# A decoder layer with its small steps placed anew and the late routing kept partly in PSUM

### What is the reference?

```python
out = softmax(q @ k.T * scale + pos) @ v          # 16 heads, 8 sequences
x = layernorm(x + out @ proj_w.T + proj_b)
x = layernorm(x + cross_attention(x, ctx))        # causal, 16 heads
scores = sigmoid(x @ router_w.T)                  # 64 experts in 8 groups
sfc = scores + correction_bias
group_scores = top_k(sfc.reshape(T, 8, 8), 2).sum(-1)
masked = where(group in top_k(group_scores, 4), sfc, 0)
tidx = top_k(masked, 8)
tw = take(scores, tidx); tw = tw / (tw.sum(-1) + 1e-20) * 2.5
routed = sum_e combine[:, e] * (square(relu(x @ up_w[e])) @ down_w[e])
y = layernorm(x + routed + square(relu(x @ shared_up_w)) @ shared_down_w)
```

### What was edited?

The small steps after a block are placed anew, on all engines. On TensorE the turn of the outputs, the projection, and the transposes of tokens come earlier in their step, and the banks change places: tokens are transposed into bank BX, queries and logits are computed in bank BM. ScalarE gathers a block's outputs one step earlier, but behind the copy of the probabilities, copies the turned outputs in the step before the one in which TensorE's program has them (TURNED is 8, TURN is 9), and copies tokens and queries at the front of the step. The log of the variance moves one step ahead. The transposes of root weights get a bank of their own order (bank 4 the first time).

The routing has 15 parts in place of 14. For sequences 4 to 7 the pairs follow one another, from steps 69 and 80, the weights are turned in step 91, and most of the intermediate tiles are slices of the PSUM banks BN and BX, so that each step has one operand in PSUM; for sequences 0 to 3 the tiles stay in SBUF. The sum of each group's best two is made by a reduction in place of an addition.

```diff
...
 LD = 4
 STEPS = MOE0 + 2 * CH + LD
 R = LD + 1
-PARTS = 14
-GATHERED, BACK, TURN, PROJ, LOG, TOKENS, USE = 7, 8, 9, 10, 11, 12, 13
-BATCHES = [(range(0, 2), 1.25), (range(2, 4), 2.5), (range(4, 6), 1.2), (range(6, 8), 1.2)]
+PARTS = 15
+GATHERED, BACK, TURN, TURNED, PROJ, LOG, NORM, TOKENS, USE = 6, 8, 9, 8, 10, 10, 11, 12, 13
+BATCHES = [(range(0, 2), 1.35), (range(2, 4), 2.7), (range(4, 6), 1.4), (range(6, 8), 1.4)]
 ROUTE0 = [NG * (NB + seqs[-1]) + USE + 1 for seqs, _ in BATCHES]
-ROUTE0[3] += 3
+ROUTE0[2] = NG * (2 * NB - 1) + TURN + 1
+ROUTE0[3] = ROUTE0[2] + int((PARTS - 2) / BATCHES[2][1]) + 2
 def part_step(q, part):
...
     B, rest = divmod(s - offset, NG)
     return B if rest == 0 and 0 <= B < 2 * NB else None
-def issued(s, offset):
-    return max(0, min((s - offset) // NG + 1, 2 * NB))
 REPS = 4
...
         def bank_of(task):
             return ps[PREP_BANKS[TASKS.index(task) % len(PREP_BANKS)]]
+        def first_root_tiles(q):
+            seqs = BATCHES[q][0]
+            if q < 2:
+                at = slice(seqs[0] % HB, seqs[0] % HB + len(seqs))
+                return root0[:, at, :], root_inv[:, at, :]
+            at = 2 * len(seqs) * E * (q - 2)
+            return tuple(ps[BX][:, at + n * len(seqs) * E:at + (n + 1) * len(seqs) * E]
+                         .rearrange("p (n e) -> p n e", e=E) for n in range(2))
+        def routing_tiles(q):
+            seqs = BATCHES[q][0]
+            size = len(seqs)
+            at = slice(seqs[0] % HB, seqs[0] % HB + size)
+            if q < 2:
+                return (r_one[:, at, :], score[:, at, :], weight[:, at, :], erep[:, at, :], root_inv[:, at, :],
+                        gtop[:, at, :], grep[:, at, :], gkeep[:, at, :], wsum[:, at])
+            bank, small = ps[BN], 3 * size * E
+            wide = [bank[:, n * size * E:(n + 1) * size * E].rearrange("p (n e) -> p n e", e=E) for n in range(3)]
+            narrow = [bank[:, small + a * size:small + (a + n) * size].rearrange("p (n e) -> p n e", e=n)
+                      for a, n in ((0, 8), (8, 16), (24, EG))]
+            return (wide[0], wide[1], wide[2], wide[0], wide[0], *narrow, bank[:, small + 32 * size:small + 33 * size])
         @block.sync
         def _(sp):
...
                                             probs_t[:, U % 3, h4 * L:(h4 + 1) * L], start=True, stop=True)
                 last.then_inc(pv_done, 1)
+            def read_tokens(B):
+                pe.wait_ge(qc_out, B + 1) if B < NB else pe.wait_ge(logit_exp, B - NB + 1)
             def back(B):
                 pe.wait_ge(ot_out, B + 1)
                 if B >= 1:
                     pe.wait_ge(on_ready, B)
+                if B >= 2:
+                    read_tokens(B - 2)
                 for g in range(NG):
                     last = nc.tensor.transpose(ps[BM][:, g * 128:(g + 1) * 128], o_t[:, B % 2, g * 128:(g + 1) * 128],
                                                ident[:, :])
...
             def turn_outputs(B):
                 pe.wait_ge(on_ready, B + 1)
                 if B >= 1:
-                    pe.wait_ge(xt_out, B)
-                if NG * B + TURN > CT[0]:
-                    pe.wait_ge(ct_out, 1)
+                    pe.wait_ge(ont_out, B)
                 nc.tensor.transpose(ps[BN][:, 0:128], o_norm[:, B % 2, :], ident[:, :]).then_inc(ont_ready, 1)
-            def read_tokens(B):
-                pe.wait_ge(qc_out, B + 1) if B < NB else pe.wait_ge(logit_exp, B - NB + 1)
             def output_projection(B):
                 pe.wait_ge(ont_out, B + 1)
                 if B >= 1:
                     pe.wait_ge(mom_ready, B)
                 if B >= 1:
-                    read_tokens(B - 1)
+                    pe.wait_ge(xt_out, B)
                 w = w_t[:, 3, :] if B < NB else wc_t[:, 3, :]
                 nc.tensor.matmul(ps[BX][:, 0:D], on_t[:, B % 2, :], w, start=True, stop=True)\
                     .then_inc(proj_ready, 1)
...
             def turn_tokens(B):
                 pe.wait_ge(x_norm, B + 1)
                 src = (x1_tok if B < NB else x2_tok)[:, B % NB, :]
-                pe.wait_ge(ont_out, B + 1)
-                if NG * B + TOKENS > CT[0]:
-                    pe.wait_ge(ct_out, 1)
-                nc.tensor.transpose(ps[BN][:, 0:D], src, ident[:, :]).then_inc(xt_ready, 1)
+                pe.wait_ge(mom_ready, B + 1)
+                nc.tensor.transpose(ps[BX][:, 0:D], src, ident[:, :]).then_inc(xt_ready, 1)
             def use_tokens(B):
                 b = B % NB
                 pe.wait_ge(xt_out, B + 1)
-                pe.wait_ge(mom_ready, B + 1)
+                pe.wait_ge(on_ready, min(B + 2, 2 * NB))
+                if B >= 1:
+                    read_tokens(B - 1)
                 if B < NB:
-                    nc.tensor.matmul(ps[BX][:, 0:L], wc_t[:, 0, :], x1_t[:, b % 2, :], start=True, stop=True)\
+                    nc.tensor.matmul(ps[BM][:, 0:L], wc_t[:, 0, :], x1_t[:, b % 2, :], start=True, stop=True)\
                         .then_inc(q_ready, 1)
                 else:
-                    nc.tensor.matmul(ps[BX][:, 0:E], x2_t[:, b * L:(b + 1) * L], rw_t[:, :],
+                    nc.tensor.matmul(ps[BM][:, 0:E], x2_t[:, b * L:(b + 1) * L], rw_t[:, :],
                                      start=True, stop=True).then_inc(logit_ready, 1)
             def turn_weights(f):
                 pe.wait_ge(root_ready, 2 * (f + 1))
-                pe.wait_ge(ont_out, issued(CT[f], TURN))
-                pe.wait_ge(xt_out, issued(CT[f], TOKENS))
+                if f == 0:
+                    pe.wait_ge(exp_done, STAGES - 2)
+                else:
+                    pe.wait_ge(ont_out, 2 * NB)
                 for n in range(HB):
-                    last = nc.tensor.transpose(ps[BN][0:E, n * L:(n + 1) * L], root[:, n, :], ident[:, :])
+                    last = nc.tensor.transpose(ps[(4, BN)[f]][0:E, n * L:(n + 1) * L], root[:, n, :], ident[:, :])
                 last.then_inc(ct_ready, 1)
             def expert_up(k):
...
                 pe.wait_ge(y_out_t, f + 1)
                 if f == 0:
                     pe.wait_ge(on_ready, 2 * NB)
+                    read_tokens(2 * NB - 1)
                 else:
                     pe.wait_ge(ymom_ready, 1)
                 for n in range(HB):
...
                     expert_up(k)
                 if at_step(s, BACK) is not None:
                     back(at_step(s, BACK))
+                if at_step(s, TURN) is not None:
+                    turn_outputs(at_step(s, TURN))
                 if at_step(s, PROJ) is not None:
                     output_projection(at_step(s, PROJ))
+                if 0 <= s - LT < STAGES:
+                    transpose_probs(s - LT)
+                if at_step(s, TOKENS) is not None:
+                    turn_tokens(at_step(s, TOKENS))
                 if at_step(s, USE) is not None:
                     use_tokens(at_step(s, USE))
-                if 0 <= s - LT < STAGES:
-                    transpose_probs(s - LT)
-                if at_step(s, TURN) is not None:
-                    turn_outputs(at_step(s, TURN))
-                if at_step(s, TOKENS) is not None:
-                    turn_tokens(at_step(s, TOKENS))
                 if 0 <= s - LV < STAGES and (s - LV) % 2 == 1:
                     values_of(s - LV - 1)
                     values_of(s - LV)
...
                     act.wait_ge(task_done, len(TASKS))
                 dst = x1_t[:, b % 2, :] if B < NB else x2_t[:, b * L:(b + 1) * L]
                 if B >= NB:
-                    nc.scalar.copy(x2_hi[:, b * L:(b + 1) * L], ps[BN][:, 0:D])
-                nc.scalar.copy(dst, ps[BN][:, 0:D]).then_inc(xt_out, 1)
+                    nc.scalar.copy(x2_hi[:, b * L:(b + 1) * L], ps[BX][:, 0:D])
+                nc.scalar.copy(dst, ps[BX][:, 0:D]).then_inc(xt_out, 1)
             def queries_out(B):
                 b = B % NB
...
                     act.wait_ge(q_ready, b + 1)
                     if b == 0:
                         act.wait_ge(q_split, 1)
-                    nc.scalar.copy(q_t[:, b * L:(b + 1) * L], ps[BX][:, 0:L]).then_inc(qc_out, 1)
+                    nc.scalar.copy(q_t[:, b * L:(b + 1) * L], ps[BM][:, 0:L]).then_inc(qc_out, 1)
                 else:
                     act.wait_ge(logit_ready, b + 1)
                     if b in (HB, HB + 2):
                         act.wait_ge(exp_read, (b - HB) // 2 + 1)
-                    nc.scalar.activation(r_exp[:, b % HB, :], ps[BX][:, 0:E], ACT.Exp, scale=-1.0)\
+                    nc.scalar.activation(r_exp[:, b % HB, :], ps[BM][:, 0:E], ACT.Exp, scale=-1.0)\
                         .then_inc(logit_exp, 1)
             def weights_out(f):
...
                 if f == 0:
                     for n in range(2):
                         act.wait_ge(qc_kept[n], 16 * 2 * (NB // 2))
-                nc.scalar.copy(root_t[:, f * HT:(f + 1) * HT], ps[BN][0:E, :]).then_inc(ct_out, 1)
```

(120 more changed lines are left out.)

### What did one profiled run look like?

One profiled execution on the slowest core, in us unless ns is written; L12 is line 12 of the kernel. 1 busy time (PEld: TensorE's weight loads), 2 busy tenths in 40 slices (PEclk: granted clock), 3 DMA queues, 4 the chain that ended last, 5 costly groups with the idle time before them and its releaser, 6 DMA issues.

```text
span 304.9 us, 6019 instructions
## 1 busy us (share of the span) xinstructions
PE 266.0 (87%) x1912; PEld 204.5 (67%) x1912; DVE 211.8 (69%) x556; ACT 218.7 (72%) x593; POOL 140.9 (46%) x135
## 2 busy tenths in 40 slices
PE   4989999999999988989685979799677999999990
PEld 3689996777777766656353654476456888878860
DVE  2698736787777777678889937598994456854524
ACT  7453634888888889998786666665866888698861
POOL 4036006000000197546440004565796898699980
PEclk9999999999999999999999679999997999999996
DMA  6627401966232336856500006553663754497301
GB/s 120 164 97 319 123 17 53 204 221 215 71 91 86 88 77 140 206 165 168 167 2 0 3 17 159 142 145 107 161 184 88 202 142 148 132 231 195 91 0 34
DMA packets 52243, 37.94 MB, mean 124 GB/s; under 512 B 15794, under 2 KB 43124, under 8 KB 52212
## 3 DMA queue, kind: packets, MB, share of 16 engines
q1 hardware_dynamic: 52212, 37.57, 45.3%
HBM read 30.48 MB, written 7.08 MB: 123 GB/s over the span
## 4 chain that ended last, share of the span: by engine, by line
PE 57%; DVE 12%; issue 10%; ACT 9%; POOL 8%; DMA 1%; POOLq 1%; ACTq 0%; DVEq 0%; SPq 0%
PE bank L697 18%; PE bank L681 9%; POOL unit_lo L608 8%; PE bank L732 7%; PE bank L742 5%; PE bank L714 4%; ACT probs L957 3%; PE bank L720 2%; PE bank L630 2%; PE bank L776 2%; PE bank L625 1%; DVE scaled L1315 1%; PE bank L637 1%; ACT on_t L978 1%; DVE probs_t L1191 1%
## 5 line engine op out<-in xcount | busy, mean ns | idle before, releaser
L608 POOL TENSOR_TENSOR unit_lo<-unit,unit_hi 128x512 fp32r<-128x512 f32 x68 | 87.1, 1296 | 49.9 <-ACT unit_hi L1048 47.5
L957 ACT ACTIVATE probs<-bank,neg_max 128x128 f32<-128x128 f32 x256 | 72.0, 394 | 10.1 <-DVE neg_max L1184 9.9
L1315 DVE SCALAR_TENSOR_TENSOR scaled<-bank,roots 128x512 f32<-128x512 f32 x64 | 43.6, 687 | 29.5 <-PE bank L697 24.9
L1047 ACT ACTIVATE unit<-scaled 128x512 f32<-128x512 f32 x68 | 42.8, 629 | 27.6 <-DVE scaled L1315 25.9
L1184 DVE TENSOR_REDUCE neg_max<-bank 128x4 f32<-128x512 f32 x64 | 43.9, 687 | 18.3 <-PE bank L720 16.7
L732 PE MATMUL bank<-ident,probs 128*128 128x128 f32 x256 | 40.4, 282 | 3.9 <-ACT probs_t L966 2.1
L1048 ACT ACTIVATE unit_hi<-scaled 128x512 fp32r<-128x512 f32 x68 | 41.9, 617 | 0.0
L732 PEld LDWEIGHTS bank<-ident,probs 128*128 128x128 f32 x256 | 29.6, 146 | 10.6 <-ACT probs L957 4.6
L720 PE MATMUL bank<-k_bd,q_stk 128*128 128x512 f32 x64 | 34.7, 542 | 0.0
L697 PE MATMUL bank<-unit_hi,w_hi 128*128 128x512 f32 x64 | 26.3, 411 | 3.9 <-POOL unit_lo L608 3.9
L681 PE MATMUL bank<-spread,rel_t 128*128 128x128 f32 x256 | 28.9, 275 | 0.0
(11 more groups left out here) (178 smaller groups left out, 477.6 us busy)
## 6 DMA issues: line engine op xcount, KB each, us to landing
roots<-root_dram SPq DMA_DIRECT2D x60, 256.0 KB, 4.3
q_stk<-q_dram SPq DMA_DIRECT2D x16, 128.0 KB, 2.9
k_bd<-k_dram SPq DMA_DIRECT2D x32, 64.0 KB, 2.4
incoming<-in_L_ffn_up_w SPq DMA_DIRECT2D x4, 512.0 KB, 4.7
q_stk<-qc_dram SPq DMA_DIRECT2D x16, 128.0 KB, 3.3
k_bd<-kc_dram SPq DMA_DIRECT2D x32, 64.0 KB, 2.6
incoming<-in_L_ffn_down_w SPq DMA_DIRECT2D x4, 512.0 KB, 4.1
k_dram<-k_hi SPq DMA_DIRECT2D x2, 512.0 KB, 3.4
```

Of the source, the lines that this page charges most:

```text
L608: nc.gpsimd.tensor_tensor(unit_lo[:, k % R], unit[:, k % 3], unit_hi[:, k % R], ALU.subtract).then_inc(lo_ready, 1)
L957: last = nc.scalar.activation(probs[:, U % 3, h4 * L:(h4 + 1) * L], ps[BS[U % 3]][:, h4 * L:(h4 + 1) * L], ACT.Exp, bias=neg_max[:, U % 4, ...
L1047: nc.scalar.activation(unit[:, k % 3], scaled[:, k % 3], ACT.Square)
L1315: ins = nc.vector.scalar_tensor_tensor(scaled[:, k % 3], h, 0.0, roots[:, n % ROOT_RING, c % ROOTS], ALU.max, ALU.mult)
```

### What were the times without the change?

| | |
|---|---|
| median of three runs (lowest to highest) | 306.14 us (304.37 to 307.34) |
| time of the profiled execution | 306.64 us |
| its span in the profile | 304.9 us |
| PE busy | 266.0 us, 87% |
| DVE busy | 211.8 us, 69% |
| ACT busy | 218.7 us, 72% |
| POOL busy | 140.9 us, 46% |

### Faster or slower?

Faster: a run takes 2.6% less time than it did.

The changed kernel takes 298.14 us (median of four runs, 296.97 to 299.01), against 306.3 us for the kernel before in the same session (median of four, 304.37 to 307.34). The ratio is 0.9738 with a 95% interval of 0.9693 to 0.9782. The profiled execution took 299.01 us, its span 297.2 us.

A forecast was written before the change was run, and what follows sets the result against it. TensorE was taken to set the pace in the experts' first third, and ScalarE to leave little room in self-attention and early cross-attention. 306.1 us less 4.5 (routing) less 3 (attention) gave about 298.5 us, range 291 to 307 us.

The forecast's parts named there:

- The routing term: Experts' first third, 210 to 240 us: with one operand per routing step in PSUM, about 4.5 of TensorE's 6.6 us idle go.
- What the clock adds: Experts' first third: what remains of TensorE's 6.6 us idle after 4.5 us go is waiting for the clock and first units.
- GpSimd is no longer held up: Routing beside the experts: with one operand of each step in PSUM, GpSimd is freed too; no separate size given.
- The attention term: Attention: earlier projection, log and token copies put slack before TensorE's 6.4 us of waits for normalised tokens, giving back 3 us.
- The way to the other side: Attention: ScalarE held 0.9 us by turned outputs in 16 blocks adds 14 us, about 312 us; slower by over 1%: 0.15.
- The later pair: Routing's last pair, starting at step 80 and turned in step 91: still well ahead of the experts' second half.
- the forecast's short duration: Routing steps of sequences 4 to 7: 128x128 elements take 0.29 us, not 1.44 us, with one operand in PSUM.

### Why was the prediction right, and where it was not?

The forecast was 298.5 us, in a range of 291 to 307 us, faster by over 1% with a chance of 0.70. Measured were 298.14 us and a ratio of 0.9738. The total is right, but partly by chance: of its two terms one (3 us for the attention) is not there, and the other (4.5 us for the routing) was sized 3 us too small, so the errors cancel.

**The main cause: VectorE's routing of sequences 4 to 7 no longer stretches beside GpSimd.** VectorE's list is full while the routing stands beside the experts (14.3 of 15 us busy from 210 to 225 us before), and TensorE waits for what comes from it. With the tiles put back in SBUF and all else as changed, nine groups of routing steps took 8.3 us more, the routing list 38.5 us in place of 31.6 us, and the kernel 307.61 us, a ratio of 1.0044 to the kernel before. With the new routing alone and the small steps placed as before, the kernel took 298.96 us, a ratio of 0.9720. So the operand in PSUM carries the gain: without it none is left, and with it the routing needs no new placement of the small steps. Whether it also needs the 15 parts and the new steps of the pairs was not tried; alone these bring nothing. With the tiles in SBUF but GpSimd's step cut from 1.30 to 0.32 us, by leaving out seven eighths of its columns, the routing steps were short again (281 ns in place of about 940 ns for two of the groups of 128x128) and the kernel took 297.08 us, a ratio of 0.9635. This shows that the stretching comes from the two engines working at once. The page "SBUF — State Buffer" of the Trainium skill says, in "SBUF: two separate sides", that VectorE and GpSimd share one pair of ports, that VectorE uses it for an instruction with two inputs in SBUF (against a GpSimd instruction that reads SBUF) or in a mode that takes both ports, and that whichever engine starts first holds it for its whole instruction while the other waits. By that rule the trace agrees: a step over 128x128 elements, 0.29 us where nothing holds it, took up to 1.44 us, less than itself and one whole step of GpSimd (1.30 us), and a step that reads a bank kept its time.

**The routing term: right in kind, 4.5 us forecast, 7.5 us measured.** The prediction took 4.5 of the 6.6 us that TensorE stood idle from 210 to 240 us. With the routing alone changed the time fell by 7.5 us (306.48 less 298.96). The term left out the idle time of 195 to 210 us (2.0 us), which belongs to the same stretch: over the three windows TensorE's idle time fell from 8.6 us to 3.0 us with the routing alone changed (5.7 us less) and to 2.2 us in the changed kernel (6.4 us less). So more of the waiting went than was forecast.

What the clock adds is less certain. The prediction counted it as something that stays. From 225 to 240 us the granted clock rose from 0.89 to 1.00, which over 15 us is at most 1.7 us; but in the changed kernel 180 to 195 us fell from 0.98 to 0.92, and with the routing alone 195 to 210 us fell from 1.00 to 0.89, so the lower clock partly moved. In that last profile the score products also took 2.5 us less than before, which was not isolated. Where the wait is long, the clock's share can be seen. With the tiles in SBUF, TensorE was busy for 0.68 us of 230 to 235 us, and from 235 to 240 us the granted clock was 0.52, close to the lower of the two levels (1.2 of 2.4 GHz). Against the changed kernel TensorE was idle 6.0 us more from 195 to 240 us, and 225 to 240 us ran at 0.77 in place of 1.00, at most 3.5 us: together at most 9.5 us, about what the medians differ by (307.61 and 298.14 us).

**"GpSimd is no longer held up": true only through its inputs.** Its step took 1.30 us before and after (medians 1296 and 1297 ns), and its idle time before that step fell from 47.5 to 39.4 us because ScalarE's squares, which follow VectorE's list, came earlier. From 195 to 240 us TensorE's waits for GpSimd's low parts, 2.9 us before, are gone. That VectorE's own length is what costs was shown by adding to it: 13 copies of a PSUM bank, 8.9 us in all, none of which stretched, brought the changed kernel to 308.41 us, a ratio of 1.0018 to the kernel before, and TensorE waited 2.4 us for the low parts again.

**The attention term: wrong, 3 us forecast, none measured.** This is the step that failed: TensorE's waits for normalised tokens (6.4 us in four waits) were taken as time that an earlier projection and earlier copies give back. With the placement alone the kernel took 305.59 us, a ratio of 0.9983 (0.9947 to 1.0019), a gain of 1.6 us at most, and the score products stretched over 123.9 us, before 123.4 us. The waits for tokens, queries and logits did fall, from 11.2 to 2.4 us, but those for ScalarE's copies of the probabilities rose from 2.1 to 15.5 us. Putting ScalarE's copies of tokens and queries back behind that copy moved a quarter of it, and left the time at 299.10 us. The prediction took room from the window of 150 to 165 us, in which no engine was full; TensorE did more there after the change (12.5 us in place of 11.0) and less in the next window (69 matrix products in place of 86), so the work moved and the stretch took as long: a window in which nothing is full is not yet time to be had. Which resource sets the pace of each attention step was not isolated further. The window of 165 to 180 us of the kernel before (us, busy us of PE, PEld, DVE, ACT, POOL, granted clock, DMA share, GB/s):

```profile
165.00:180.00 15.00, 11.61 (x86) 7.77 (x87) 11.82 (x61) 10.97 (x40) 0.00 (x0) 0.68 0.01 2
```

and 150 to 180 us of the changed kernel:

```profile
150.00:165.00 15.00, 12.52 (x128) 8.86 (x128) 13.48 (x58) 14.26 (x52) 5.11 (x6) 1.00 0.13 38
165.00:180.00 15.00, 7.49 (x69) 5.19 (x69) 13.82 (x66) 10.13 (x36) 0.00 (x0) 0.96 0.01 2
```

**The way to the other side: its wait came, its price did not.** The prediction feared that ScalarE, asked for the turned outputs before its exponentials, would be held 0.9 us in each of 16 blocks, and put 312 us on it. No row stood behind the 0.9 us; and 312 is the whole forecast of 298.5 us and 14 us, though the text speaks of the routing's gain alone, which would give about 316 us. The changed kernel shows the wait at that size; waits of ScalarE from 50 to 195 us:

```profile
ACT on_t L1001 <- PE bank L788: 14.1, 15, 1.9
...
ACT probs L980 <- DVE neg_max L1208: 4.9, 5, 1.6
```

and in the same view of the kernel before:

```profile
ACT probs L957 <- DVE neg_max L1184: 9.9, 14, 2.6
ACT probs_t L966 <- PE bank L732: 8.2, 14, 1.1
ACT x_t L1002 <- PE bank L786: 2.5, 6, 0.8
```

The 14.1 us of 15 waits (0.94 us each) took the place of waits for the maxima (9.9 down to 4.9 us) and for the transposed probabilities (8.2 us before, 0.8 us after), and the attention took as long as before. The size of the wait was met by luck; what the prediction had wrong is that it would come on top.

**The later pair was in time.** The weights of sequences 4 to 7 are turned two steps later than before, and TensorE waited 1.2 us for them, before 2.7 us.

### What carries over to other kernels?

Where VectorE's list is full and GpSimd works beside it, compare each small step's duration with the same form elsewhere in the trace: steps with all tensors in SBUF that take 0.5 to 1.4 us where 0.17 to 0.29 us is seen elsewhere may be had back by placing one operand of each in PSUM, if they are products, sums of two tiles, comparisons, scalings or copies, the forms that stretched here. Their excess, added up over the stretch in which another engine waits, is a first size of the gain: here 8.3 us of excess against 9.5 us of kernel time, the clock included. A named wait is no gain until the engine behind it is shown to have room: here 11.2 us of waits of TensorE became 2.4 us, and 13.4 us others took their place.

### What did the runs show of the hardware?

- Small steps stretch as well. A step over 128x2 elements took a mean of 876 ns beside GpSimd and 148 ns with its source in PSUM; a copy of 128x8 elements 624 and 166 ns.
- Not every step with tiles in SBUF stretches. Replacements of matched values over 128x64 elements (209 and 218 ns), sums along a row (286 and 300 ns) and the reciprocal (954 and 966 ns) took about the same with tiles in SBUF as with PSUM, GpSimd busy in both. The maxima of eight within the groups have their tiles in SBUF in the changed kernel too, so not every step of its routing has an operand in PSUM; they took 153 and 154 ns in the same two kernels.
- The reciprocal of 128x128 elements takes 0.95 to 0.97 us in every place, while products and sums of two tiles of that size take 0.29 us; the forecast's short duration doesn't hold for it.
- An operand in PSUM costs little. The same step (adding one) over 128x128 elements, undisturbed, took 243 ns from SBUF to SBUF and 284 ns from SBUF into a bank; the other forms above took 9 to 14 ns more. The page "VectorE: DVE Perf Modes" of the Trainium skill says, in "Why PSUM operands drop a tier", that the mode which reads one tensor through both SBUF read ports is not to be had with an operand in PSUM; by that rule the trace agrees in direction, with 41 ns lost for a step of this size.
